# Order of the first loads in a two-layer gated cross-attention kernel: third batch before the table fill, later weights inside the loop

## The edit

The first loop loads three batches instead of two, so that the third batch is asked for ahead of the fill; the fill follows it; the 14 transfers of `load_attention1` are asked for in the round b = 2 of the main loop, behind that round's loads and store. The transfers themselves, and all other engines' programs, are as before.

```diff
-                for b in range(2):
+                for b in range(3):
                     load_x(b)
                     if b == 0:
                         s.wait_ge(ready, 1)
                     load_c(b)
                 fill(s, dram, c)
-                load_attention1(nc, s, a, c)
-                load_x(2)
-                load_c(2)
                 for b in range(B):
                     if b + 3 < B:
                         load_x(b + 3)
@@
                     if b + 3 < B:
                         load_c(b + 3)
+                    if b == 2:
+                        load_attention1(nc, s, a, c)
                     if b == B - 4:
                         s.wait_ge(c["filled"], 16 * fills(dram))
                         load_experts0(s, a, c)
```

## The computation

```python
def _L0_xattn_ref(x, context, Wq, Wk, Wv, Wo, bo):      # H = 8, D = 64
    q = (x @ Wq).reshape(B, Nq, H, D)
    k = (context @ Wk).reshape(B, Nkv, H, D)
    v = (context @ Wv).reshape(B, Nkv, H, D)
    sim = jnp.einsum('bihd,bjhd->bhij', q, k) * SCALE
    attn = jax.nn.softmax(sim, axis=-1)
    out = jnp.einsum('bhij,bjhd->bihd', attn, v).reshape(B, Nq, H * D)
    return out @ Wo + bo
...
x = x + jnp.tanh(g_xattn[0]) * _L0_xattn_ref(_layernorm(x), ctx_768, L0_xattn_Wq, ...)
x = x + jnp.tanh(g_ffn[0]) * _L0_ffn_ref(_layernorm(x), ...)          # 8 experts, top 2
x = x + jnp.tanh(g_xattn[1]) * _L1_xattn_ref(ctx_768, _layernorm(x), mask_BxS2_bk0, ...)
x = x + jnp.tanh(g_ffn[1]) * _L1_ffn_ref(_layernorm(x), ...)          # 16 experts, top 4
return x
```

## Baseline

| | |
|---|---|
| median of 3 runs | 2151.57 us (2151.31 to 2154.27) |
| profiled execution, its own time | 2151.75 us |
| span of the profile | 2150.0 us |
| TensorE matmul busy | 1955.2 us (91%) |
| VectorE, ScalarE, GpSimd busy | 1348.4, 917.3, 1147.7 us |
| mean granted TensorE clock | 0.955 |

### Its profile

How to read it: one execution, slowest core, us unless ns; L and a number is a source line. 1 busy time by engine, 2 the same in 40 slices (tenths; PEclk the granted TensorE clock), 3 DMA queues, 4 the chain that set the end, 5 groups by cost and what they waited for, 6 DMA issues and landing times. The chain is left out here.

```text
span 2150.0 us, 40169 instructions
## 1 busy us (share of the span) xinstructions
PE 1955.2 (91%) x11418; PEld 1350.0 (63%) x11418; DVE 1348.4 (63%) x4050; ACT 917.3 (43%) x2321; POOL 1147.7 (53%) x1375
## 2 busy tenths in 40 slices
PE   5999999999999279999769999999999559999997
PEld 4777777777777168888635555555555425555554
DVE  3677777777776533223248888878888525555554
ACT  2434344444433323333247767766766213333332
POOL 1344444444444345454437888888888514444444
PEclk8999999999999689999979999999999579999999
DMA  6011101011116023333211111111117364555554
GB/s 167 26 39 27 39 27 39 27 39 37 29 53 229 8 40 52 53 50 55 43 33 36 54 54 55 55 50 50 55 55 228 99 189 81 82 82 82 80 84 64
DMA packets 140296, 142.25 MB, mean 66 GB/s; under 512 B 31626, under 2 KB 130674, under 8 KB 139832
## 3 DMA queue, kind: packets, MB, share of 16 engines
q1 hardware_dynamic: 94282, 86.60, 13.9%
q0 software_dynamic: 37888, 44.51, 12.9%
q10 hardware_dynamic: 7918, 8.57, 1.2%
HBM read 89.88 MB, written 51.94 MB: 66 GB/s over the span
## 5 line engine op out<-in xcount | busy, mean ns | idle before, releaser
L779 POOL TENSOR_SCALAR prob<-prob,rc 100x363 f32<-100x363 f32 x256 | 157.1, 623 | 355.3 <-DVE rc L634 355.3
L1826 POOL DMA_INDIRECT out<-y,xr x115 | 177.9, 1547 | 246.9 <-DVE y L1857 131.6
L1924 PE MATMUL psG<-expert_w,xgT 128*128 x460 | 219.6, 600 | 2.7 <-ACT xgT L1885 2.7
L980 PE MATMUL psJ<-wkv,cTn 96*121 96x512 f32 x384 | 180.8, 609 | 0.0
L558 ACT ACTIVATE prob<-psS,nm 100x361 f32<-100x361 f32 x256 | 141.6, 561 | 53.9 <-DVE nm L629 50.6
L1525 POOL DMA_INDIRECT acc<-y,slots x57 | 90.3, 1584 | 136.5 <-DVE y L1619 129.4
L629 DVE TENSOR_REDUCE nm<-psS 100x2 f32<-100x722 f32 x128 | 115.1, 899 | 71.8 <-PE psS L457 71.6
L1432 POOL DMA_INDIRECT rows<-row,pos_of x128 | 137.8, 1077 | 35.6 <-issue 30.1
L1889 ACT ACTIVATE gate<-pre 128x256 f32<-128x256 f32 x115 | 47.9, 416 | 249.6 <-DVE pre L1842 249.6
L1941 PE MATMUL psD<-expert_w,hT 128*128 x460 | 128.9, 402 | 12.6 <-ACT hT L1895 8.1
L1596 DVE TENSOR_TENSOR hid<-psU,gate 128x512 f32<-128x512 f32 x57 | 39.4, 692 | 159.1 <-PE psU L1716 159.1
(11 more groups left out here) (307 smaller groups left out, 5100.2 us busy)
## 6 DMA issues: line engine op xcount, KB each, us to landing
xr<-rows SPq DMA_DIRECT2D x115, 136.5 KB, 2.6
expert_w<-in_L_ffn_moe_w SPq DMA_DIRECT2D x8, 1024.0 KB, 13.8
bias<-in_L_ffn_b ACTq DMA_DIRECT2D x3, 2048.0 KB, 15.9
ctx<-in_ctx SPq DMA_DIRECT2D x32, 181.5 KB
cT<-in_ctxT SPq DMA_DIRECT2D x32, 180.5 KB
cT<-in_ctxT SPq DMA_DIRECT2D x64, 90.2 KB
expert_w<-in_L_ffn_moe_w SPq DMA_DIRECT2D x8, 512.0 KB, 12.7
expert_w<-in_L_ffn_W1T SPq DMA_DIRECT2D x16, 256.0 KB
```

The lines of the kernel that those rows point to most:

```text
L779: g.tensor_scalar(prob[:, q, :], prob[:, q, :], rc[:, q:q + 1], 1.0, ALU.mult, ALU.mult).then_inc(prob_done, 1)
L980: mm = t.matmul(ph[0:rows, 0:cols], lhs, wt[:, k, :], start=k == 0, stop=k == 1)
L1826: g.indirect_dma_start(acc, bass.IndirectOffsetOnAxis(row_token[:, j % RING, :], 0), y[:, j % 4, :], None, compute_op=ALU.add).then_inc(sc ...
L1924: mm = t.matmul(psG[:, r, :], xT[:, r, k, :], w13[:, bass.ds(e, 1), k, :], start=k == 0, stop=k == 1)
```

## Forecast, written ahead of the run

The prediction took TensorE as the bound, with one stop at the loop's start. 6.2 us for the stop plus 5.8 us for the low clock, less 1 us taken back, gave 11 us: 2140.5 us, between 2136.5 and 2146.5.

## On the chip

Change in run time: -0.49%.

The changed kernel took 2140.44 us (median of 6 runs, 2138.79 to 2145.53) against 2151.44 us before (median of 6, 2148.44 to 2154.27): a ratio of 0.9951, 95% interval 0.9939 to 0.9964, or 11.0 us less. The profiled execution took 2142.73 us, with a span of 2141.0 us.

A forecast was written before the change was run, and what follows sets the result against it.

The forecast's parts named there:

- The stop and its size: Start of the first attention's loop: TensorE's idle time before the second batch's queries goes, worth 6.2 us.
- When the third batch could be asked for: SyncE's queue: the third batch is asked for at about 24.3 us, when GpSimd frees the buffer, 8.6 us earlier.
- What made the third batch late: SyncE's queue: the table fill and the second attention's weights stood ahead of the third batch, asked for at 32.94 us.
- the old delay of 7.5 us: Third batch, ask to ScalarE's copy (32.94 to 40.41 us): even so it lands near 32 us, before wanted at 33.7.
- The clock: TensorE after the stop: the low granted clock goes too, 0.50 x 8.4 us + 0.16 x 10 us = 5.8 us.
- 1 us taken back: Second pair's transposes on TensorE: at full clock they wait longer for GpSimd's probabilities, an estimated loss of 1 us.
- The rival that the clock falls even without the stop: TensorE at the loop's start: the stop goes but the clock falls anyway, 2145 us; no separate chance given.
- The weights in the third round: Main loop: the fill, then the weights in the third round, move off the path, being needed rounds later.
- The rival feared 11.3 us of asking there: Third round: asking for weights delays later loads, an 11.3 us stop plus 5.8 us low clock, 2157.7 us; slower: 0.03.

## Afterwards

### Why the prediction was right

**The main cause.** 11.0 us went because TensorE no longer stops at the start of the first attention's loop. Before, it stopped for 6.18 us, because the context of the third batch landed behind 1.5 MB of weights that were asked for ahead of it and are needed only in round 8; after the stop its granted clock was 0.50, the lower of its two levels (1.2 GHz), for 11.6 us, and the same work took 19.61 us instead of 15.25 us. With only the weights moved, and the 3.2 MB fill of the tables still ahead of the third batch, the stop was gone and the time was 2142.70 us, against 2152.15 us for the kernel before, ratio 0.9962 (0.9952 to 0.9973). The price of the clock was seen by itself: with matmuls filling the stop, and every load as late as before, the clock stayed at 1.00 and the work behind the stop took 15.26 us; the time was 2147.81 us against 2152.15 us, ratio 0.9983 (0.9971 to 0.9994).

**The stop and its size (forecast 6.2 us).** The prediction followed the wait back from TensorE's queries through ScalarE's copy of the third context to SyncE's ask for it. In the changed kernel ScalarE's copy waits for nothing and the queries follow the keys at once: 6.3 us by the trace.

**When the third batch could be asked for (forecast 24.3 us).** At 25.11 us, 0.02 us after GpSimd let go of the buffer. That the buffer, and not the queue, would set the time held; the 0.8 us are the later start of that execution (its first matmul 19.30 against 18.48 us).

**What made the third batch late.** The prediction named the fill and the weights together and did not part them. They are not alike. The fill ahead of the third batch costs nothing: without the weights ScalarE did not wait at all. The eight small constants (about 4.5 KB) cost nothing either, when they alone of the weights stood ahead of the third batch, although SyncE took 8 us to ask for them (2141.19 us in one run). The five matrices and the bias alone brought most of the loss back: a stop of 4.12 us, the clock at 0.67 over the ten microseconds from 40 us, and the sixth batch asked for at 91.75 us, where the changed kernel asks for it at 84.22 us and the kernel before at 93.65 us (2149.59 us in one run, beside 2150.56 us for the kernel before). Large and small together stopped TensorE for 6.18 us: the asking for all of them put the batch's own ask off to 32.94 us, and that alone made it about 3 us late. (An estimate: its last ask ended at 34.88 us, the engines need about 2 us from there, as with the small constants alone ahead, and ScalarE wanted it at 33.70 us.) So the prediction's reckoning with the old delay of 7.5 us from ask to copy was a bound only; that delay was the time to move what was left of the 1.5 MB ahead of the batch, and then the batch's own 0.46 MB. The Trainium skill, "DMA: Bandwidth & Descriptors", section "Issuing engines are not separate DMA queues", says that starting transfers from more engines saves only the time to initiate them, usually small beside the transfer itself. The rows agree only in part: a later ask with little ahead of it (29.91 us) was in time and an earlier ask with 1.5 MB ahead of it (28.65 us) was not, but the 8 us of asking for 4.5 KB were not small. Asking for the third batch from another engine was not tried.

**The clock (forecast 5.8 us, and 1 us taken back).** By the rows the stretch behind the stop became 4.36 us shorter, nearly all of it between the queries and the first keys behind them (windows before, then after):

```profile
41.59:53.21 11.62, 11.33 (x49) 9.11 (x50) 4.74 (x10) 2.63 (x10) 2.57 (x5) 0.50 0.15 43
36.53:43.81 7.28, 6.31 (x50) 4.99 (x50) 5.28 (x10) 2.67 (x10) 4.20 (x7) 1.00 0.47 120
```

TensorE's matmul time there fell by 5.0 us (11.33 to 6.31). 0.68 us of that was taken back, since the transposes of the second pair of heads now wait 0.97 us for GpSimd's probabilities where they waited 0.29 us. So the clock's term was 0.8 us too large, and what was taken back 0.3 us too large. The forecast had halved all 11.6 us at the lower clock. But 0.29 us of them was waiting, and of the matmuls only the queries halved (3.49 to 1.76 us from their start to the next group's). The second pair's six transposes fell only from 1.47 to 1.04 us, as they now wait for GpSimd a second time, after the first three (weight loads of the changed kernel):

```profile
41.39 0.39 PEld L464 LDWEIGHTS psT<-ident,prob 100*121 100x121 f32 x3 [0.16 <-POOL prob L778]
```

GpSimd's step for that pair took 1.14 us at either clock. The other groups saved 44 to 46% of their time; why not half was not measured. In the sum the misses cancel in part: 6.3 + 5.0 - 0.7 = 10.7 us by the trace, against 6.2 + 5.8 - 1.0 = 11.0 us. The rival that the clock falls even without the stop (2145 us) did not come: it was 1.00 from 40 to 60 us. The Trainium skill, "TensorE: Matmul & The Clock Gate", "Part 1: The HAM clock gate", says: "the default state is throttled, and activity releases the throttle." The trace agrees: 0.50 behind the idle 6.18 us, 1.00 in the same stretch with matmuls put into it.

**The weights in the third round (forecast: off the path).** The rival feared 11.3 us of asking there and a new stop, at 2157.7 us. The asking took 7.6 us (87.46 to 95.10), and SyncE then waited ten microseconds for a buffer before the next ask. Nothing was late. Leaving the weights where they were and moving only the third batch gave a time that cannot be told from it: 2142.94 us against 2152.15 us before, ratio 0.9957 (0.9940 to 0.9974).

**In all:** forecast 2140.5 us, measured 2140.44 us. The time agrees better than the steps do, and that is luck: the medians of the orders without the stop lie between 2140.4 and 2142.9 us, and single runs of one kernel are up to 10 us apart.

### What to carry to other kernels

When a load is late, look for the bytes that stand in the queue ahead of it and for when they are needed: large loads for a later stage, asked for between two batches of this one, are paid for by this one's engines, while a fill that drains before the next batch is wanted, or a row of tiny loads, need not be. The asking counts as well, where it puts off the ask of a batch that is wanted soon. A stop of TensorE can be priced twice, by its length and by the stretch at the lower clock behind it (here 6.2 and 4.4 us); the second price was less than half of the stretch (4.4 of 11.6 us), as not all of the work there took half the time at the higher clock. Filling a stop with matmuls whose result is not used tells the two prices apart without moving any load.

### What the runs showed of the hardware that was not expected

In these rows SyncE's time for one ask hung more on the queue than on the load. Right behind the fill the first four asks took 1.44 us and then 1.25 to 1.31 us each, whether they were constants of about 1 KB or matrices of 256 to 512 KB. The same four constants, asked for in the third round with no fill ahead, took 0.45 to 0.59 us each, and all 14 asks together 7.6 us instead of 11.2 us. What limits an ask behind the fill was not measured.
